# Level-0 pixel gather of a vision tower: 20 blocks from one-hot products and 12 from GpSimd, in place of 24 and 8

## The edit

`PICKED` goes from 24 to 20, and so `GROUPS` from 6 to 5 and GpSimd's gathers of level 0 from 8 to 12. The calls for the sixth group go: TensorE's two halves of `pick(5)`, VectorE's `hots(5)` and `pick(5)`. What waited for `GROUPS` now waits for 5: the transposes of the second half and SyncE's loads of w2a and w2b. ScalarE's loop of `low_copy` and the host's index lists follow `PICKED`.

```diff
-PICKED = 24
+PICKED = 20
 GROUP = 4
 GROUPS = PICKED // GROUP
...
             last.then_inc(pe_t, 1)
-            pick(5, 0, 2)
             pe.wait_ge(tokw_in, 96)
             level0_tokens(0, 3)
             level0_tokens(1, 3)
...
             last.then_inc(pe_y, 1)
-            pick(5, 2, 4)
-            pe.wait_ge(picked, GROUPS - 1)
+            pe.wait_ge(picked, GROUPS)
...
             pick(2)
-            hots(5)
             pick(3)
...
                                 ).then_inc(bnw_ready, 1)
-            pick(5)
-
             def output_weights(part):
```

## The program it belongs to

```python
def _level(x, idx, W, b, p, gp):
    h = H // p
    t = x.reshape(Bsz, C, h, p, h, p).transpose(0, 2, 4, 3, 5, 1).reshape(Bsz, h * h, p * p * C)
    t = t[:, idx]                                        # the reordering; level 0: p = 1, 4096 rows
    t = t.reshape(Bsz, h * h // gp, gp * p * p * C)      # 16 pixels a token: 256 tokens
    return t @ W.T + b

outs = [_level(x, idx, W, b, p, GP) for idx, W, b, p in Ws]          # three levels
outs = [outs[0]] + [_interp_linear(o, n_tokens) for o in outs[1:]]
y = jnp.concatenate(outs, axis=-1) @ Wf.T + bf
...
# then: spiking attention, top-1 experts (w1a, w2a), linear attention, top-2 experts (w1b, w2b)
```

## The kernel as it stood

| what | value |
|---|---|
| time, median of 3 (range) | 326.06 us (325.95 to 327.91) |
| profiled execution, its own time | 328.64 us |
| span of its profile | 326.7 us |
| mean granted TensorE clock | 0.971 |
| busy PE, PEld | 292.3, 237.4 us |
| busy DVE, ACT, POOL | 194.4, 139.5, 139.0 us |
| chain that ended last: PE, DVE, DMA, issue | 64%, 19%, 10%, 3% of the span |

### One profiled run, no edit

One profiled execution on the slowest core, in us unless ns is written; L12 is line 12 of the kernel. 1 busy time (PEld: TensorE's weight loads), 2 busy tenths in 40 slices (PEclk: granted clock), 3 DMA queues, 4 the chain that ended last, 5 costly groups with the idle time before them and its releaser, 6 DMA issues.

```text
span 326.7 us, 9276 instructions
## 1 busy us (share of the span) xinstructions
PE 292.3 (89%) x3427; PEld 237.4 (73%) x3427; DVE 194.4 (59%) x596; ACT 139.5 (43%) x321; POOL 139.0 (43%) x159
## 2 busy tenths in 40 slices
PE   7799998989979899999989999998689999999920
PEld 2785565765479899999867777764348999999920
DVE  6993474675635344442546888776847555555516
ACT  3222535626356566667243345340024454445500
POOL 4772100050563544322132566764054676665320
PEclk9999999997999999999999999999989999999975
DMA  7735998020379656610300000000038776677127
GB/s 190 166 106 158 417 404 323 3 96 2 108 212 294 218 163 192 183 63 25 99 0 2 14 14 14 15 21 28 1 104 275 222 210 182 194 210 193 45 77 248
DMA packets 23752, 44.87 MB, mean 137 GB/s; under 512 B 5044, under 2 KB 14392, under 8 KB 23720
## 3 DMA queue, kind: packets, MB, share of 16 engines
q1 hardware_dynamic: 16632, 34.42, 32.9%
q0 software_dynamic: 4160, 7.72, 8.8%
q10 hardware_dynamic: 2928, 2.29, 2.4%
HBM read 37.73 MB, written 6.69 MB: 136 GB/s over the span
## 4 chain that ended last, share of the span: by engine, by line
PE 64%; DVE 19%; DMA 10%; issue 3%; ACT 1%; POOL 1%; DVEq 1%; ACTq 0%; SPq 0%; POOLq 0%
PE ps L704 59%; PE ps L707 4%; DMA y_rows<-ys,did 3%; DMA xg<-xn_rows,gid 2%; DMA w2a<-y_rows 2%; DMA w_space<-in_w1a 2%; DMA w2a<-in_low 2%; DVE w_space L2005 1%; DVE stats L1639 1%; DVE ohr L1815 1%; DVE w2b L1546 1%; DVE w_space L1559 1%; DVE w2a L1553 1%; DVE w_space L2002 1%; DVE mv L1641 1%
## 5 line engine op out<-in xcount | busy, mean ns | idle before, releaser
L704 PE MATMUL ps<-xgT,w_space 64*128 64x128 f32 x1092 | 70.1, 276 | 2.9 <-DMA w_space<-in_w1a 1.8
L704 PEld LDWEIGHTS ps<-xgT,w_space 64*128 64x128 f32 x1092 | 65.6, 188 | 6.7 <-issue 4.2
L704 PE MATMUL ps<-w_space,hT 64*128 64x192 f32 x728 | 68.0, 328 | 1.0 <-DVE ys L1913 1.0
L704 PEld LDWEIGHTS ps<-w_space,hT 64*128 64x128 f32 x728 | 59.4, 188 | 1.3 <-issue 1.1
L636 POOL DMA_INDIRECT y_rows<-ys,did x36 | 36.3, 1009 | 53.0 <-DVE ys L1913 53.0
L627 POOL DMA_INDIRECT xg<-xn_rows,gid x38 | 36.9, 971 | 39.6 <-DVE did L1842 25.1
L704 PE MATMUL ps<-ones 128*128 128x512 bf16 x151 | 39.8, 410 | 1.2 <-DVE ones L1530 1.2
L603 POOL TENSOR_TENSOR rstd<-var_eps,mhalf 128x1 f32<-128x1 f32 (+1 forms) x28 | 16.6, 594 | 49.4 <-DVE var_eps L1645 49.2
L1896 DVE COPY xgT<-ps 128x256 f32<-128x256 f32 x38 | 16.1, 424 | 31.7 <-PE ps L707 27.2
L1414 ACT ACTIVATE w_space<-w2b 128x768 f32 x23 | 19.4, 843 | 28.0 <-PE ps L704 19.6
L1401 ACT ACTIVATE hT<-ps,b1a 128x128 f32<-128x128 f32 x90 | 24.8, 375 | 11.8 <-PE ps L704 11.7
(11 more groups left out here) (232 smaller groups left out, 462.3 us busy)
## 6 DMA issues: line engine op xcount, KB each, us to landing
w_space<-in_w1b SPq DMA_DIRECT2D x23, 384.0 KB
w_space<-in_w1a SPq DMA_DIRECT2D x15, 576.0 KB, 4.3
w2a<-in_w2a SPq DMA_DIRECT2D x8, 576.0 KB, 7.3
w2b<-in_w2b SPq DMA_DIRECT2D x8, 384.0 KB, 12.7
xn_rows<-xn SPq DMA_DIRECT2D x16, 96.0 KB, 1.6
region<-bn_rows ACTq DMA_DIRECT2D x2, 384.0 KB, 4.3
b2a<-in_b2a SPq DMA_DIRECT2D x1, 768.0 KB, 14.4
y_rows<-ys SPq DMA_DIRECT2D x1, 768.0 KB, 12.1
```

What stands on the lines that cost most here:

```text
L704: return nc.tensor.matmul(o, l, r, start=start, stop=stop)
```

## Measured

New time over old: 1.0161, so slower.

The kernel after took 332.00 us (median of 4 runs, 331.56 to 332.74) beside 326.99 us (325.95 to 331.08) for the kernel before: a ratio of 1.0161, interval 1.0121 to 1.0202. That is slower by more than 1%, and above the top of the predicted range, 330.5 us. The profiled execution took 331.56 us with a span of 329.5 us. A ratio with an interval leaves out some of a kernel's longest executions; medians and ranges are of all of them.

What follows compares the result with a forecast made beforehand. The prediction took TensorE to bound the kernel where the change acts. It added late gathers and the early weight load's slowing, 0.7 to 3.8 us, likeliest 2.0, to 326.06, giving 328.1 us, range 325.6 to 330.5.

Steps and rivals of the forecast that it cites:

- TensorE bounds this stage and all it does late is passed on: Level-0 stage: waits chain unbroken on TensorE from 21.78 us to the second half's transposes at 33.24 us and beyond, in order.
- The removed matmuls save about 1 us, and TensorE comes to the second half's transposes at 32.2 us: TensorE ahead of those transposes: dropping two 12-matmul runs saves about 1 of 2.3 us, arriving about 32.2 instead of 33.24.
- Four more gathers put the last start at 31.1 to 31.6 us: GpSimd, level-0 gathers: eight start between 16.5 and 26.1 us; four more put the last start at 31.1 to 31.6 us.
- The weight load starts about 5 us earlier: Expert weight load: following group 4 instead of group 5, it starts about 5 us before the earlier 27.95 us.
- The last gather lands at 34 to 35.5 us, plus up to 1.5 us for the early weight load: Level-0 gathers: landing takes 2.3 to 4.1 us, passing 33.24 by 0.7 to 2.3, plus up to 1.5 from weight transfers.
- All of the gathers' lateness lies on the path: At the second half's transposes: the last gather's lateness adds fully to kernel time, 0.7 to 3.8 us, likeliest 2.0.
- The other side: landings near 2.3 us and a gain, 325.2 us: Second half's transposes: landings near 2.3 us hide the wait, removed matmuls stay gain, about 325.2 us; no separate chance given.

## Afterwards

### Why the prediction was wrong

The forecast was 328.1 us, slower by 0.7 to 3.8 us; measured were 332.00 us against 326.99, ratio 1.0161 (1.0121 to 1.0202). The direction was right, the size and the mechanism of the loss were not. That the direction came out is in part luck: it was forecast from a wait for the last gather, and the kernel after has no such wait.

**Main cause.** The change takes 24 matmuls (2.3 us) from TensorE. Without them the granted clock fell to 0.5 at about 24.3 us and stayed there to about 37.9 us; the work from the first projection of levels 1 and 2 to the next stage's first transposes took 16.6 us (23.98 to 40.57) instead of 10.5 (25.87 to 36.35), and the first expert gather began 4.37 us later (89.10 against 84.73). The removal alone is enough for that: with only these matmuls left out of the kernel before, the clock fell at 25.4 us, before the weight load had started, that gather began 4.5 us later and the time was 1.0104 of before (1.0048 to 1.0159).

A second part of the change is also enough without the first, and the two losses do not add up: the loads of the experts' weights moved ahead by 6.6 us (21.36 for 27.95), among the last of the twelve gathers. In the kernel after, only the matmuls' TensorE work put back gave 1.0215 (1.0075 to 1.0355), only the load held back gave 1.0156 (1.0097 to 1.0216), and both together 0.9999 (0.9960 to 1.0039). How the early load costs its time, once the matmuls are back, is not shown. One execution (338.27 us, with five filler matmuls, whose results nothing uses, in place of the second twelve) held its clock, waited 3.97 us for the last gather and lost the clock in that wait. Another (332.75 us, with the TensorE work put back) waited for no gather; its clock fell at 29.7 us already. The clock also fell in one execution with that work back and the load held, at 28.6 us (331.72 us in all), so the load is not needed for such a fall; whether it makes the fall more frequent the runs do not say.

Point by point:

- *TensorE bounds this stage and all it does late is passed on.* Right within this part of the kernel: the delay of 4.2 us at the next stage's transposes (40.57 against 36.35) is 4.4 us at the experts.
- *The removed matmuls save about 1 us, and TensorE comes to the second half's transposes at 32.2 us.* This is the step that failed: it put what the removal does to the clock at nothing. In the kernel after TensorE came there at 36.69 us, and its first projection of levels 1 and 2 took 6.06 us instead of 3.64. The durations added up were fair at full clock: in the execution that held it, with the first twelve matmuls gone and five filler matmuls in place of the other twelve, TensorE was there at 32.4 us. The page before even showed that the clock can fall in a busy stretch: its slice from 74 to 82 us reads 7 tenths where PE reads 9.
- *Four more gathers put the last start at 31.1 to 31.6 us.* Nearly so: 30.9 us.
- *The weight load starts about 5 us earlier.* It started 6.6 us earlier. The prediction took the group's time from the kernel before, but without the sixth group's comparisons VectorE reaches the fifth group's reduction at 20.38 us instead of 21.82.
- *The last gather lands at 34 to 35.5 us, plus up to 1.5 us for the early weight load.* Where it could be read beside an early load, the landing was within that, at 36.3 us, but by two errors that offset each other. With the load held the gathers had all landed by 33.4 us, earlier than forecast; beside the early load it was 2.9 us later, about twice the price put on that, for which the prediction had no row. Median landing times were 2.4 us with the load held and 5.8 us in its midst. The Trainium skill, "DMA: Bandwidth & Descriptors", section "Queues, rings and completion order", says that each DMA engine goes round its queues a packet at a time; the rise from 2.4 to 5.8 us beside a 400 GB/s load agrees with that.
- *All of the gathers' lateness lies on the path.* Not in the kernel after, where TensorE arrives at 36.69 us and waits for no gather. It did lie there in the one execution of 338.27 us, which held the clock to that point, waited 3.97 us, and lost the clock during the wait (0.73, then 0.50).
- *The other side: landings near 2.3 us and a gain, 325.2 us.* It did not happen, and it did not add up: after a last start of 31.1 to 31.6 us a landing of 2.3 us ends at 33.4 to 33.9 us, past the 33.24 us of before, so the removed matmuls could not be kept as gain. Even with the load held and TensorE's work as before, the time was only that of before.

The Trainium skill, "TensorE: Matmul & The Clock Gate", section "HAM oscillation — how this bites in real kernels", describes how a wait for DMA drops TensorE to half clock, so that the work after it starts slow. The 3.97 us wait agrees (0.50 behind it). The fall at 24.3 us has no such wait: the longest pause ahead of it is 0.74 us, and here the measurement decides: the clock fell without one.

What stays open: the trigger of the fall itself. Without the 24 matmuls, the three profiled executions lost the clock at 24.3 to 25.6 us, early in the projection. With wide fillers at both places of the removed matmuls, or with matmuls of the old shape (load early or held), the profiled executions held it to about the end of the projection and lost it at 28.6 to 29.7 us; with the old shape, the load held and six fillers (two before) ahead of the transposes, the profiled one kept it. The kernel before has longer executions too (7 of 31 took 330.1 to 332.5 us), and none of those was profiled. The stage sits near an edge, and the runs do not say which quantity marks it.

### What to carry to other kernels

Price a removal of TensorE work by the stage's granted clock as well as by its length: where the rest of a stage is thin work, the matmuls that go may be what holds the clock (here their removal alone cost 1.0104), and the test is cheap (take them away alone, or put matmuls of the same shape in their place). A wait on a count that becomes smaller also releases what else hangs on it; see which transfers then start earlier and whose landings they delay. When undoing one half of a change gains nothing, undo both halves together before calling either harmless: of two changes that each cost the time alone, taking back one may show no gain.

### What the runs showed of the hardware

- In the kernel after, TensorE's clock fell to half with the engine never idle for longer than 0.74 us at a time ahead of the fall; it took some 13.6 us to come back, through work at half pace that read as 4.00 of 4.00 busy. With the load held back in that kernel, the clock fell the same way at DMA shares of 0.12 and 0.10, so the weight load was not needed for it.
- A fall came with no pause in the trace ahead of it, too: with TensorE's work put back and the load held, PE read 6.00 of 6.00 us busy from 18 to 24 us and 4.00 of 4.00 from 24 to 28 us, and the clock fell at 28.6 us.
- A gather of 128 rows of 48 bytes landed in 2.4 us (median) on quiet DMA engines and in 5.8 us beside a 400 GB/s load. GpSimd's own time for it stayed at 0.94 us.
- Of one kernel (TensorE's work put back, load held), executions of 326.5 to 329.2 us had mean clocks of 0.972 to 0.986, and two of 331.7 and 332.9 us had 0.958 and 0.962. The one of 331.7 us was profiled and shows the fall in this stage; that the shorter ones kept the clock there is inferred.
